# Output projection split round the transposes, one FFN product moved ahead, adapters' product a tile earlier, query biases loaded to another place

## The diff under test

The output projection of the turn before is done in halves, one ahead of each part of the transposes; in the turn before last it is one half and two single tiles. The copies on ScalarE follow that order. In the last turn the products of the second FFN block stand round the second transposes, and those of the third block stand ahead of the last output projection, not behind it; the first down product waits for the copies of y bank by bank. The adapters' product of the next chunk, and its mask on VectorE, stand ahead of the last tile of a chunk. The biases of q go to a part of memory that is free sooner: their load follows that of wv directly, and the load of `wd_sb`, which lies over them, waits in addition for the 13th read. In the selected block's attention the first copy of transposed probabilities stands between the exponentials of the two heads of group 1.

```diff
@@ -194,7 +194,7 @@
         wv_sb = at("wv_sb", AY + 49152, [KD, NHKV * HD], F32)
         wo_sb = at("wo_sb", AX1, [NHQ, D], F32)
         wd_sb = at("wd_sb", AB, [NF1, D], F32)
-        bias_sb = at("bias_sb", AS, [(NHQ + 2 * NHKV) * HD], F32)
+        bias_sb = [at("bias_q", AB + 16384, [NHQ * HD], F32), at("bias_kv", AS + 8192, [2 * NHKV * HD], F32)]
         qT2 = at("qT2", AY, [NHQ, SEL], F32)
         kT2 = at("kT2", AY + 16384, [NHKV, SEL], F32)
         v2 = at("v2", AB + 24576, [NSB, NHKV * HD], F32)
...
@@ -569,6 +572,7 @@
             sp.dma_start(wq_sb[:, 2:KD, :], wq[:, 2:KD, :]).then_inc(qkv_in, 16)
             sp.dma_start(wk_sb[:, :, :], wk).then_inc(qkv_in, 16)
             sp.dma_start(wv_sb[:, :, :], wv).then_inc(qkv_in, 16)
+            sp.dma_start(bias_sb[0][:, :], bias[:, 0:NHQ * HD]).then_inc(bias_in[0], 16)
 
             def tile_rows(dram, n):
                 return dram.rearrange("(n p) d -> n p d", p=P)[bass.ds(n, 1)].rearrange("a p d -> (a p) d")
...
@@ -603,14 +607,13 @@
                 sp.wait_ge(h_stored[i], 16 * NPAIR // 2)
                 sp.wait_ge(out_stored[i], 16 * NPAIR // 2)
             sp.wait_ge(scored, NPAIR)
-            for n in range(2):
-                cols = slice(n * NHQ * HD, (n + 1) * NHQ * HD)
-                sp.dma_start(bias_sb[:, cols], bias[:, cols]).then_inc(bias_in[n], 16)
+            sp.dma_start(bias_sb[1][:, :], bias[:, NHQ * HD:2 * NHQ * HD]).then_inc(bias_in[1], 16)
             for sb in range(NSB):
                 sp.wait_ge(sel_in[sb], 16)
             sp.dma_start(wo_sb[:, :, :], wo).then_inc(wo_in, 16)
             WD_EARLY = NF1 - 4
             sp.wait_ge(qkv_done, 14)
+            sp.wait_ge(qkv_read, 13)
             sp.dma_start(wd_sb[:, 0:WD_EARLY, :], wdown[:, 0:WD_EARLY, :]).then_inc(wd_in, 16)
             sp.wait_ge(qkv_done, 16)
             sp.dma_start(wg_sb[0][:, :, :], wgate[:, 0:2, :]).then_inc(wg_in, 16)
...
@@ -774,16 +776,20 @@
                                               start=True, stop=True, skip_group_check=True)
                     mm.then_inc(pv_done, 1)
 
+            def out_project_tile(c, e):
+                out = PS[:, y_bank(c) + e // 2, (e % 2) * CA:(e % 2 + 1) * CA]
+                n = 0
+                for k in range(KD):
+                    for a, b in PASSES:
+                        mm = nc.tensor.matmul(out, w_sb[3][a][:, k, e * P:(e + 1) * P], oT[b][:, k, :],
+                                              start=(n == 0), stop=(n == 3 * KD - 1))
+                        n += 1
+                if e % 2:
+                    mm.then_inc(wo_done, 1)
+
             def out_project_half(c, bank):
                 for e in (2 * bank, 2 * bank + 1):
-                    out = PS[:, y_bank(c) + bank, (e % 2) * CA:(e % 2 + 1) * CA]
-                    n = 0
-                    for k in range(KD):
-                        for a, b in PASSES:
-                            mm = nc.tensor.matmul(out, w_sb[3][a][:, k, e * P:(e + 1) * P], oT[b][:, k, :],
-                                                  start=(n == 0), stop=(n == 3 * KD - 1))
-                            n += 1
-                mm.then_inc(wo_done, 1)
+                    out_project_tile(c, e)
 
             def out_inputs(c):
                 pe.wait_ge(ot_hi, 2 * c + 2)
...
@@ -801,8 +807,12 @@
                 keys(i + 1)
                 queries(i + 1)
                 if i:
-                    out_project(i - 1)
-                prob_transposes(i)
+                    out_inputs(i - 1)
+                    out_project_half(i - 1, 0)
+                prob_transposes(i, 0)
+                if i:
+                    out_project_half(i - 1, 1)
+                prob_transposes(i, 1)
                 values(i + 1)
                 attend(i)
 
...
@@ -846,20 +856,24 @@
             queries(NCA - 1)
             out_inputs(NCA - 3)
             out_project_half(NCA - 3, 0)
-            prob_transposes(NCA - 2)
-            out_project_half(NCA - 3, 1)
+            prob_transposes(NCA - 2, 0)
+            out_project_tile(NCA - 3, 2)
+            prob_transposes(NCA - 2, 1)
+            out_project_tile(NCA - 3, 3)
             attend(NCA - 2)
             scores(NCA - 1)
             values(NCA - 1)
             out_project(NCA - 2)
             pe.wait_ge(v_copied, 2 * NCA)
             gate_up(0, 0, 0)
-            prob_transposes(NCA - 1)
+            prob_transposes(NCA - 1, 0)
             pe.wait_ge(y_copied, 2 * NCA - 2)
             gate_up_inputs(0, 1, 0)
             gate_or_up(0, 1, 0, 0)
+            prob_transposes(NCA - 1, 1)
+            gate_or_up(0, 1, 0, 1).then_inc(gu_done, 1)
             attend(NCA - 1)
-            gate_or_up(0, 1, 0, 1).then_inc(gu_done, 1)
+            gate_up(0, 2, 0)
             out_project(NCA - 1)
 
             def down(g, f, c):
...
@@ -873,6 +887,8 @@
                     pe.wait_ge(acc_added, NCF * g + c)
                 w = [wtab(blk, a) for a in range(2)]
                 for d in range(KD):
+                    if isinstance(s, int) and s == 0 and d >= 2:
+                        pe.wait_ge(y_copied, 2 * NCA - 3 + d)
                     for n, (a, b) in enumerate(PASSES):
                         mm = nc.tensor.matmul(PS[:, d, :], w[a][0:rows, 2 * D + d * P:2 * D + (d + 1) * P],
                                               hs_of(s, p)[b][0:rows, :], start=(f == 0 and n == 0),
...
@@ -887,8 +903,6 @@
                     else:
                         down(*before)
 
-            gate_up(0, 2, 0)
-            pe.wait_ge(y_copied, 2 * NCA)
             down(0, 0, 0)
             down(0, 1, 0)
             for g in range(len(GROUPS)):
...
@@ -938,10 +952,14 @@
                                               start=(n == 0), stop=(n == 3 * KD - 1))
                         n += 1
                 mm.then_inc(xa_done, 1)
+
+            def linear_chunk(c):
                 if c == 0:
                     pe.wait_ge(acc_added, NCF * len(GROUPS))
                 for t in range(NT):
                     m = NT * c + t
+                    if t == NT - 1 and c + 1 < NCF:
+                        adapters_in(c + 1)
                     if m >= 2:
                         pe.wait_ge(scored, m - 1)
                         pe.wait_ge(out_added, m - 1)
...
@@ -974,6 +992,7 @@
             pe.wait_ge(w1_hi, 3)
             pe.wait_ge(w1_lo, 3)
             pe.wait_ge(mul_done, group_step[-1])
+            adapters_in(0)
             for c in range(NCF):
                 linear_chunk(c)
 
...
@@ -1255,11 +1272,14 @@
                     copy_keys(i + 1, 0)
                     copy_keys(i + 1, 1)
                 copy_queries(i + 1)
+                if i:
+                    copy_y(i - 1, 0, stored=i > 1)
+                copy_prob(i, 0)
                 if i and i != NCA - 2:
-                    copy_y(i - 1, stored=i > 1)
-                copy_prob(i)
+                    copy_y(i - 1, 1, stored=i > 1)
+                copy_prob(i, 1)
                 if i == NCA - 2:
-                    copy_y(i - 1)
+                    copy_y(i - 1, 1)
                 if i - 1 in made_in_turn:
                     table_high(made_in_turn[i - 1])
                 if i < NCA - 2:
...
@@ -1441,10 +1467,13 @@
                 if r == 4:
                     root_selected(1)
             act.wait_ge(wo_in, 16)
-            exps2(1)
+            exps2_head(1, 0)
+            copy_prob2(0)
+            exps2_head(1, 1)
             for g in range(NG2):
                 for h in range(HG * g, HG * g + HG):
-                    copy_prob2(h)
+                    if h:
+                        copy_prob2(h)
                     if h:
                         copy_out(h - 1)
                 if g + 2 < NG2:
...
@@ -1802,6 +1831,10 @@
                                         PS[:, 4, :].rearrange("p (b t) -> p b t", t=S),
                                         admask[:, c * per:(c + 1) * per].unsqueeze(2).to_broadcast([P, per, S]),
                                         ALU.mult).then_inc(xa_masked, 1)
+
+            def linear_tiles(c):
+                if c == 0:
+                    mask_of_chunk(0)
                 dve.wait_ge(xa_hi, c + 1)
                 dve.wait_ge(xa_masked, c + 1)
                 nc.vector.tensor_tensor(xas[1][:, :], xa[:, :], xas[0][:, :].bitcast(F32), ALU.subtract).then_inc(xa_lo, 1)
...
@@ -1809,6 +1842,8 @@
                     split_x1(c + 1)
                 for t in range(NT):
                     m = NT * c + t
+                    if t == NT - 1 and c + 1 < NCF:
+                        mask_of_chunk(c + 1)
                     dve.wait_ge(h_copied, m + 1)
                     if m:
                         dve.wait_ge(scored, m)
```

More of the change, by code:

```diff
@@ L469, in adaln_ffn_kernel, with bias_of @@
         SCORE_BANK = 5
+        def bias_of(tile):
+            return bias_sb[tile // 4][:, (tile % 4) * 512:(tile % 4 + 1) * 512]
         RANK_AT = [(6, 0), (4, 0)]
@@ L749, in scores, with prob_transposes @@
```

(46 more changed lines are left out.)

## The program it belongs to

```python
# layer 0, attention: beta = min(cond, 4)
scores = einsum('bhqd,bhkd->bhqk', q * beta, k) / sqrt(32)   # causal mask
x0 = einsum('bsd,ed->bse', softmax(scores) @ v, Wo)
# layer 0, FFN: each weight is lut[idx]
x = x + (silu(x0 @ gate.T) * (x0 @ up.T)) @ down.T
# layer 1, linear with adapters
h = x @ W.T + ((x @ A[adapter].T) @ Bm[adapter].T) * scalings[adapter]
# layer 1, block on the 8 best tokens of each sequence
sel = h[top_k(h @ w_router, 8)]
q, k, v = rms_norm(sel) @ wq + bq, ... @ wk + bk, ... @ wv + bv   # rope on q and k
x1 = sel + softmax(q @ k.T / sqrt(128)) @ v @ wo
processed = x1 + (silu(rms_norm(x1) @ w_gate) * (rms_norm(x1) @ w_up)) @ w_down
out = x + h;  out[selected] = x + gate * processed + (1 - gate) * sel   # gate = sigmoid(score)
```

## Where the time went without the edit

| what | value |
|---|---|
| time, median of 3 | 885.94 us (885.35 to 887.36) |
| profiled execution's own time, span | 887.96 us, 886.2 us |
| TensorE (PE) busy | 853.3 us, 96% |
| VectorE (DVE), ScalarE (ACT) busy | 668.5 us (75%), 378.6 us (43%) |
| TensorE's wait for prob (L755), 5 waits in all | 5.1 us; 0.86 us of it in the last turn |
| output projection in an ordinary turn (L783, 48 matmuls) | 5.92 us |
| DMA from 625 to 628 us | 431 GB/s |
| last chain: PE, DVE, ACT, DMA | 74%, 13%, 6%, 4% |

### Its profile

How to read it: one execution, slowest core, us unless ns; L and a number is a source line. 1 busy time by engine, 2 the same in 40 slices (tenths; PEclk the granted TensorE clock), 3 DMA queues, 4 the chain that set the end, 5 groups by cost and what they waited for, 6 DMA issues and landing times.

```text
span 886.2 us, 13659 instructions
## 1 busy us (share of the span) xinstructions
PE 853.3 (96%) x5384; PEld 716.2 (81%) x5384; DVE 668.5 (75%) x825; ACT 378.6 (43%) x829; POOL 8.5 (1%) x14
## 2 busy tenths in 40 slices
PE   7899999999999999989999999999999999997997
PEld 6899999998878788877888888888788445787996
DVE  5798887898898998798998885534454777877764
ACT  5776877678752222121221212222222112776562
POOL 1000000000000000000000000000000000000000
PEclk9999999999999999999999999999999999997999
DMA  8102111210624101010010101002736533621000
GB/s 276 43 26 67 45 47 43 67 43 20 214 88 186 36 0 36 1 36 18 18 37 1 55 0 61 1 0 106 285 119 237 200 145 143 284 97 47 1 0 24
DMA packets 26162, 69.79 MB, mean 79 GB/s; under 512 B 3200, under 2 KB 11776, under 8 KB 24064
## 3 DMA queue, kind: packets, MB, share of 16 engines
q1 hardware_dynamic: 25632, 67.53, 21.3%
q0 software_dynamic: 480, 1.57, 0.5%
HBM read 55.98 MB, written 13.11 MB: 78 GB/s over the span
## 4 chain that ended last, share of the span: by engine, by line
PE 74%; DVE 13%; ACT 6%; DMA 4%; issue 2%; SPq 1%; POOL 0%; DVEq 0%; ACTq 0%
PE PS L826 22%; PE PS L877 11%; PE PS L1121 5%; PE PS L1013 5%; PE PS L732 4%; PE PS L955 4%; PE PS L670 4%; ACT prob L1213 4%; PE PS L783 3%; PE PS L1133 2%; PE PS L1058 2%; PE PS L746 2%; PE PS L772 1%; DMA h_dram<-h_tile 1%; DVE spare L1513 1%
## 5 line engine op out<-in xcount | busy, mean ns | idle before, releaser
L826 PE MATMUL PS<-ys,wtabA 128*128 (+1 forms) x576 | 135.3, 390 | 0.8 <-DVE hf L1729 0.8
L826 PEld LDWEIGHTS PS<-ys,wtabA 128*128 128x128 f32 x576 | 107.6, 188 | 24.2 <-issue 1.3
L1300 ACT ACTIVATE sg<-PS 128x512 f32<-128x512 f32 x42 | 25.2, 599 | 187.8 <-PE PS L826 187.8
L826 PE MATMUL PS<-ys,wtabB 128*128 (+1 forms) x384 | 89.7, 389 | 0.0
L826 PEld LDWEIGHTS PS<-ys,wtabB 128*128 128x128 f32 x384 | 72.1, 188 | 15.0
L670 PE MATMUL PS<-xs,w_sb 128*128 128x256 f32 x672 | 82.3, 284 | 0.1
L670 PEld LDWEIGHTS PS<-xs,w_sb 128*128 128x128 f32 x672 | 80.9, 192 | 1.4 <-issue 1.4
L1213 ACT ACTIVATE prob<-prob,negmax 128x64 f32<-128x64 f32 x256 | 62.9, 336 | 8.7 <-DVE negmax L1657 8.6
L877 PE MATMUL PS<-hs,wtabA 128*128 128x512 f32 x272 | 66.5, 389 | 0.0
L1729 DVE TENSOR_TENSOR hf<-sg,PS 128x512 f32<-128x512 f32 x42 | 28.9, 689 | 43.7 <-PE PS L826 23.3
L877 PEld LDWEIGHTS PS<-hs,wtabA 128*128 128x128 f32 x272 | 51.1, 188 | 10.6
(11 more groups left out here) (228 smaller groups left out, 1450.6 us busy)
## 6 DMA issues: line engine op xcount, KB each, us to landing
idx_raw<-in_idx SPq DMA_DIRECT2D x22, 384.0 KB, 3.0
y_dram<-yc SPq DMA_DIRECT2D x8, 512.0 KB, 3.8
y_raw<-y_dram SPq DMA_DIRECT2D x4, 1024.0 KB, 8.3
h_dram<-h_tile SPq DMA_DIRECT2D x16, 256.0 KB, 2.0
out_rows<-out_tile SPq DMA_DIRECT2D x16, 256.0 KB, 2.1
wo_sb<-in_wo SPq DMA_DIRECT2D x1, 4096.0 KB, 13.5
wg_sb<-in_wgate SPq DMA_DIRECT2D x2, 2048.0 KB, 9.0
wu_sb<-in_wup SPq DMA_DIRECT2D x4, 1024.0 KB, 7.7
```

Source lines behind the costliest of these rows:

```text
L826: mm = nc.tensor.matmul(PS[:, 4 + 2 * (f % 2) + q, :], w[a][:, q * D + k * P:q * D + (k + 1) * P], ys[b][:, k, bass.ds(c * CF, CF)], start ...
```

## Expected

With TensorE busy 96% of the span, the prediction counted only its waits that the change touches or may lengthen: -0.3 + 2.5 - 1.4 - 0.6 = +0.2 us on 885.94, so 886.2 us, range 883.9 to 888.4.

## Timing with the edit

Run time stayed within half a per cent, up by 0.45%.

The changed kernel takes 890.39 us (median of 14 runs, 887.55 to 893.7); the kernel before, run beside it 14 times, takes 886.29 us (885.26 to 887.43). The ratio is 1.0045 with a 95% interval of 1.0033 to 1.0057: slower by about 4.0 us. Its times scatter over 6 us, those of before over 2 us here and over 4.7 and 5.1 us when it ran again beside the experiments, so the scatter by itself says little. The profiled execution took 893.7 us, with a span of 891.9 us (before: 886.2 us); it is the longest of the 14, so single lines of it show places and not medians.

A forecast was written before the change was run, and what follows sets the result against it.

The forecast's parts named there:

- The lead from the turn before last: Attention, turn before last: one output tile fills TensorE's 1.85 us wait for prob, giving 1.3 us of lead.
- The last turn: Attention's end: 0.86 us more filled, but third gate/up product waits for hf until 251.64; most lead lost, about -0.3 us.
- The store behind the q biases: Adapters: 1 MB of q biases ahead of the store h_tile's copy awaits, 2.4 us at 431 GB/s; +2.5 us on TensorE.
- That the store queues behind the loads: Adapters: the DMA store that held the h_tile copy 8.64 us lands just after wv, issued at 614.32.
- Rope and prob2T: Rope: TensorE's 1.36 us wait for turned_b vanishes, -1.4 us; selected block: first prob2T copy goes earlier, -0.6 us.
- The other side: Store not held up by the biases and last turns' lead survives: near 882.7 us; faster by over 0.2% had chance 0.22.

## Review

### Why the prediction was wrong

The forecast was no change, 886.2 us (883.9 to 888.4); the kernel takes 890.39 us against 886.29 us, slower by 0.45%.

- **The main cause.** The change makes two waits of TensorE long, 3.8 us ahead of the third FFN block's product in the last turn and 4.3 us for out_tile among the adapters' tiles, and behind each the granted clock falls to 0.50, the 1.2 GHz level. In their places the kernel before waited 1.68 and 0.86 us at full clock. With the last turn's order and the late load of the q biases both put back, and all else of the change kept, the kernel took 882.7 us, ratio 0.9968 (0.9956 to 0.998). With the last turn alone put back it took 886.93 us, with the load alone put back 885.35 us. By the ratios each of the two costs between 2.6 and 4.3 us, depending on whether the other is there. The cost of the early load comes for the larger part only together with the adapters' product a tile ahead (below); why these two together hold up the queue is open.
- **The lead from the turn before last: right.** The forecast was that one output tile would fill the wait for prob and give 1.3 us. The wait went from 1.85 to 0.43 us, and the last turn's scores came 1.34 us earlier, start-up taken off. Of this lead 0.71 us went in a new wait for ys ahead of the first FFN product.
- **The last turn: the step that failed first.** The forecast saw that the third block's product waits for the first block's result on VectorE, and put the part up to the FFN at -0.3 us. That result came at 250.45 us, and without the clock the sum would have been near: from the first transposes to the first down product the kernel lost 3.40 us, and 2.99 us of it is the product itself, 8.62 us against 5.63 us; the 0.4 us that are left stand against the -0.3. The forecast did not ask what would stand in front of that wait: 3.01 us of FFN work (half of the second block's product) that stood behind the product with the values now stand ahead of it, so TensorE sat idle for 3.83 us and went on at the lower clock. The step counted end times and put the clock at nothing. With both moved products back in their places the wait was 1.60 us, the product took 5.63 us, and the kernel 886.93 us; which of the two moves costs more was not measured. The Trainium skill, "TensorE: Matmul & The Clock Gate", section "Part 1: The HAM clock gate", has a gate that passes half of the pulses, 1.2 GHz, after idle time. The trace agrees, with 0.50 from 250 to 256 us behind the wait.
- **The store behind the q biases: mechanism right, size wrong.** The forecast was that 1 MB more ahead of the first tile's store would lengthen the wait for out_tile by 2.5 us, the bytes over the rate. It grew by 3.44 us (0.86 to 4.30), and the product behind it took 1.58 us more (4.59 against 3.01): 5.27 us were lost in this stretch. The early load without the rest of the change lengthened the wait by 1.7 us only, less than the bytes over the rate, and that kernel took 886.11 us, ratio 1.0007 (0.9995 to 1.0019), no different from before. The rest comes with the adapters' product a tile ahead, which the forecast had called neutral: added to the early load, it took the wait from 2.56 to 4.27 us and the ratio from 1.0007 to 1.0050.
- **That the store queues behind the loads: right.** The same store was awaited 8.64 us before, 12.08 us with the early load and 7.95 us with the load put back. The Trainium skill, "DMA: Bandwidth & Descriptors", section "Queues, rings and completion order", says that each DMA engine takes the descriptors of one ring in order. The trace agrees: the store issued at 623.73 us let the copy go at 639.52 us, just after the biases had landed at 638.8 us.
- **Rope and prob2T: right, with some luck in the sum.** The forecast gave back 1.4 us at the wait for turned_b and 0.6 us at that for prob2T. The first, 1.36 us, went; the second went from 1.25 to 0.7 us. Together they brought 1.8 us. The trace gains 2.44 us from the first q tile to the end, but the rest is a low clock near 810 us, behind a wait that is 4.1 us in both kernels: it lasted some 7 us in this execution and some 10 us in that of the kernel before.
- **The other side: a number met by luck.** The strongest way to a faster kernel was put at 882.7 us, if the store were not held up by the biases and the lead survived, with the wait for turned_b gone. The kernel with the load and the last turn put back took 882.7 us, but by another sum: its wait for turned_b was still 1.1 us, and it gained 1.6 us of waits for prob, 0.9 us for out_tile (which the forecast did not count on that side), 0.5 us for prob2T and 0.3 us for turned_b.

### What to carry to other kernels

Before a filler is moved, look for the wait that it fills now: a product that leaves the place behind a dependency opens an idle stretch there, even when all its own inputs are early. Price a wait of TensorE that grows to several microseconds as the wait plus a stretch at the lower clock, here 1.2 to 3.0 us more. A load that is free to start early is not free if short stores that release buffers stand behind it in the same queue; take the load's place in the queue from the next stage's need, and test a reordering together with the load: here the wait grew by 1.7 us with the early load alone, shrank with the reordering and a late load (from 0.86 us to 0.17 us or none), and grew by 3.4 us with the reordering and the early load. When a total comes out as forecast, check its terms one by one; two of the sums here met theirs with other terms.

### What the runs showed of the hardware

- The clock fell behind every wait of 3.8 us or more inside these kernels: 8.62 and 7.34 us for 24 matmuls that take 5.63 us, and 4.59, 4.75 and 5.03 us for 12 that take 3.0 us. Behind waits up to 1.9 us it stayed at 1.00. Between the two it went either way: behind one of 2.56 us it fell in one kernel (4.26 us) and not in another (3.00 us), and behind a wait of 2.3 us for hf in the FFN, which all eight kernels have, it fell in two (before and after) and not in the six others. The product behind it in the kernels before, after and with both put back:

```profile
393.64 7.34 PE L826 MATMUL PS<-ys,wtabC 128*128 x24 [2.32 <-DVE hf L1729]
```

```profile
396.52 7.34 PE L836 MATMUL PS<-ys,wtabC 128*128 x24 [2.34 <-DVE hf L1758]
```

```profile
391.63 5.75 PE L836 MATMUL PS<-ys,wtabC 128*128 x24 [2.36 <-DVE hf L1758]
```

- What a wait costs in clock differs between executions: behind the wait of 4.1 us for `hsel_normed`, the same in all eight traces, the low clock lasted from some 3 us (the kernel with the last turn put back) to some 10 us (the kernel before). Within one kernel the longer times go with the lower mean clock: of 29 runs of the kernel before, the shortest took 884.24 us at 0.995 and the longest 888.91 us at 0.989. So one trace is not enough to price a change of a microsecond or two.
- A transfer's landing is late when one part of it is late: in the kernel with the full change the DMA had fallen to 23 to 35 GB/s for the last half microsecond before the copy that waited for the store, against some 400 GB/s in the two microseconds ahead of that.
